# Attention 2: the norm's mean in another PSUM bank and earlier, and two queues in another order

## The chip, the cores and the metric

The kernel runs on all 8 cores of one Trainium2 chip. Each core has 8 of the 64 sequences and shares nothing with the others. A core has TensorE (PE), VectorE (DVE), ScalarE (ACT), GpSimd (POOL) and SyncE (SP), which here only issues transfers. Each engine runs its own queue in order, and they meet through semaphores. The metric is the device time in microseconds of the slowest core; lower is better.

## What is computed

A sequence has 144 tokens of 256 features: 16 from an image's patches, 128 of text. Three layers follow each other; the change lies in the second.

```python
h = concat([tok(x), txt])                     # embedding
h = h + attn1(layernorm(h))                   # 16 heads, full softmax, fc, + its own input
y = layernorm(h)
y = y + attn2(rmsnorm(y, w_ln1))              # latent keys, RoPE, causal, 16 heads
h = h + (y + moe(rmsnorm(y, w_ln2)))          # 8 experts, top 2, and a shared one

def layernorm(x):  m = mean(x);  return (x - m) / sqrt(var(x) + eps)
def attn2(x):
    q = x @ Wq;  latent, k_rope = split(x @ Wkva)     # per head 32 nope + 32 rope
    q = [q_nope, rope(q_rope)];  k = [latent @ Wkvb, rope(k_rope)]
    att = softmax(mask(q @ k.T) / 8);  return (att @ v) @ Wo
```

## The kernel before

A core takes its 8 sequences (`seqs`; T is 144, P is 128) one after another through attention 1, then through attention 2, and then all 1152 tokens in three chunks of 384 through nine experts. Features lie on the partitions, two tiles of 128. The order on each engine is written out by hand: for each engine a loop over `s`, whose body calls the steps. `A` is attention 1, `B` attention 2, `M` the experts. Everything below is about B's loop.

Period `s` of this loop works on three sequences at once: the softmax of `s`, the projections of `n = s + 1`, and the norms of `m = s + 2`.

- **Norms of m.** `add_tiles` (GpSimd, L1199) adds the two feature tiles into `xs`; `mean` (TensorE, L837) is a matmul of `xs` with a matrix of 1/256 into PSUM bank 7; `centre` (VectorE, L1015) subtracts it, into `xc`; `square` (ScalarE, L1110), `add_squares` (GpSimd, L1204), `var` (TensorE, L845, also bank 7), `inv_std` (ScalarE, L1115 and L1118) give `rstd`; `rms_terms` (VectorE, L1020 and L1022), `inv_mean_square` (ScalarE, L1123 and L1125) and `rms_norm` (VectorE, L1027 and L1031) give `xr`, the input of the projections. `layer_norm` (GpSimd, L1210) makes `x1`, which the residual adds; `rstd` is a single buffer, so the next `rstd` waits for it, and it waits for the `x2` of two sequences before, as `x1` has two buffers.
- **Projections of n.** `project_rope` (L875) starts the period on TensorE, `rope_raw` (ScalarE, L1141 and L1142) copies it to `raw`, `project_nope` (L858) follows. The rotation is `turn` (a shuffle, L1047), `times_sin` (L1053) and `rotate` (L1059) on VectorE and `times_cos` (L1215) on GpSimd. `nope_high` (ScalarE, L1132 and L1135, semaphore `qnh`), `nope_low` (VectorE, L1039), `rope_short` and `rope_high` (ScalarE, L1147 and L1152) and `rope_low` (GpSimd, L1221) split the queries into high and low parts. `stack` sends these four by 16 DMAs from SyncE's queue (L804) into `b_stacks`, four each in the order `qnh`, rope high, nope low, rope low. `keys_low` is GpSimd's L1226.
- **Softmax of s.** `cast` (ScalarE, L1160, four of them, and `cast_rem`, L1164) makes short copies of the stacked queries once all 16 DMAs have landed. `scores` 0 to 3 (TensorE, L901 and L904, banks 0 and 1 in turn) feed `maxima` (VectorE, L1069); `split_max` (L1083, the CAST, and L1085) makes `nmax_parts` of them; `turn_max` (TensorE, L929, bank 7) and `max_rows` (ScalarE, L1170) turn it; `scores_t` 0 to 3 (TensorE, L938 to L944, banks 4 and 5) make the transposed scores, with the maximum taken off; `exps` (ScalarE, L1176) the exponentials, and `weigh` (TensorE, L968 and L971) the weighted values. `scores_t_rem` (L954 to L959), `exps_rem` (L1184 and L1185) and `weigh_rem` (L985) do the last 16 queries.
- **Output of s - 1.** `weighed_out` and `weighed_rem_out` (VectorE, L1092 and L1098, semaphore `oz`) bring it to `ouz`; `inv_sums` (ScalarE, L1191 and L1193) and `divide` (GpSimd, L1232) give `ot`; `project_out` (TensorE, L996, bank 6) and `residual` (VectorE, L1104) give `x2`.

ScalarE also turns two experts' weights per period from s=1 on (L1582 and L1583), and VectorE their low parts (L1476 and L1477). In s=2 GpSimd clears and loads the experts' rows (`load_rows`, L1365 and L1368). In s=6 and s=7 the norms of the experts' chunks take the place of B's: `M.square` (L1562), `M.add_squares` (L1613), `M.mean_square` (TensorE, L1397), `M.norm_low` (GpSimd, L1618), `M.add_residuals` (GpSimd, L1623), which adds `x2` to `h` for the final sum. In the experts, `M.hidden_low` (GpSimd, L1629) comes once per expert.

In the printed parts `sem[...]` counts what is done, `wait_ge` waits for a count, and `need` waits only where the count is above zero.

## Time and profile before

| | us |
|---|---|
| three runs | 420.04, 418.97, 420.30; median 420.04 |
| the profiled execution, its own time | 418.99 |
| its span, slowest core (core 3) | 417.2 |
| spans of the 8 cores | 415.2 to 417.2 |
| busy of core 3: PE, DVE, ACT, POOL | 362.3, 243.3, 226.2, 163.9 |
| B's loop on core 3 (first to last copy to `ouz`) | about 153 to 314 |

All rows below are of core 3. The profile's page gives shares of the whole span, which mixes three stages. The windows give busy time in a stretch; the chain of waits follows the work that ended last backwards; the timeline lists instructions by start. A busy TensorE row is the time in which some matmul was under way, with the matmuls' ends modelled, and neighbours overlap by about 0.1 us.

### The profile page before, as it was taken

To read this page: it belongs to the slowest core of one execution; us is meant where nothing else is said; L and a number is where in the kernel's file an instruction comes from. 1 tells how busy PE (TensorE), PEld (TensorE's weight loads), DVE (VectorE), ACT (ScalarE), POOL (GpSimd) and SP (SyncE) were. 2 spreads that over 40 slices of the span, in tenths; PEclk is the share of its full clock that TensorE was granted. 3 is DMA by queue.
4 is the path that set the end of the run, shared out by engine and by line. 5 is a ranking of instruction groups with operands and counts; after the bars stand their busy time and mean duration, and the time that the engine had idled before them with its cause. 6 is when DMAs were issued, how large, how long until landed. Compare 5 with 4: busy or idle time off the path is not lost.

```text
span 417.2 us, 9937 instructions; the slowest of 8 cores (415.2 to 417.2 us)
## 1 busy us (share of the span) xinstructions
PE 362.3 (87%) x3776; PEld 310.0 (74%) x3776; DVE 243.3 (58%) x679; ACT 226.2 (54%) x513; POOL 163.9 (39%) x193
## 2 busy tenths in 40 slices
PE   4477589888898788999999899998799999999996
PEld 4465467676675567878787778776678989998996
DVE  5163679888888828456575757563642443544433
ACT  1154166768756645567676767676554453343331
POOL 2255345565433516251715242433402633442331
PEclk9596599999999789999999999999989999999999
DMA  7968855644550222434333332313000000100101
GB/s 174 302 145 175 159 165 131 134 109 89 111 133 0 51 66 61 97 108 121 78 120 81 113 85 70 90 26 96 19 2 2 2 0 2 38 2 0 39 1 38
DMA packets 22527, 33.73 MB, mean 81 GB/s; under 512 B 5916, under 2 KB 14012, under 8 KB 22480
## 3 DMA queue, kind: packets, MB, share of 16 engines
q1 hardware_dynamic: 20896, 31.84, 30.0%
q0 software_dynamic: 864, 0.85, 1.6%
q8 instruction: 30, 0.49, 0.5%
q10 hardware_dynamic: 720, 0.41, 0.5%
q14 instruction: 17, 0.14, 0.1%
HBM read 18.54 MB, written 5.90 MB: 59 GB/s over the span
## 4 chain that ended last, share of the span: by engine, by line
PE 41%; issue 17%; DVE 14%; ACT 12%; POOL 12%; DMA 2%; ACTq 0%; POOLq 0%; DVEq 0%
PE psum L1433 10%; PE psum L1458 5%; PE psum L996 3%; DMA e_pos<-in_pos 2%; POOL b_roped_lo L1221 2%; PE psum L450 2%; ACT b_stack_b L1160 2%; PE psum L330 2%; DVE m_up L1476 1%; POOL a_rest L633 1%; POOL b_x L1210 1%; PE psum L875 1%; PE psum L968 1%; POOL a_part L639 1%; ACT b_rz L1191 1%
## 5 line engine op out<-in xcount | busy, mean ns | idle before, releaser
L1433 PE MATMUL psum<-m_xn,m_up 128*128 128x384 f32 x324 | 61.5, 339 | 0.0
L1433 PEld LDWEIGHTS psum<-m_xn,m_up 128*128 128x128 f32 x324 | 56.2, 188 | 0.9 <-issue 0.6
L1629 POOL TENSOR_TENSOR m_hidden<-m_hidden,m_hidden 128x384 fp32r<-128x384 f32 x26 | 26.9, 1034 | 57.8 <-ACT m_hidden L1608 57.8
L1608 ACT ACTIVATE m_hidden<-m_hidden 128x384 fp32r<-128x384 f32 x26 | 13.6, 525 | 46.8 <-DVE m_hidden L1544 41.0
L1541 DVE TENSOR_TENSOR m_gated<-psum,m_silu 128x384 f32<-128x384 f32 x23 | 12.8, 558 | 40.2 <-PE psum L1433 25.8
L1215 POOL TENSOR_TENSOR b_with_cos<-b_raw,b_rope_cos 128x720 f32<-128x720 f32 x8 | 13.7, 1714 | 56.2 <-ACT b_raw L1142 56.2
L1458 PE MATMUL psum<-m_hidden,m_down 128*128 128x384 f32 x156 | 31.2, 336 | 0.0
L592 ACT ACTIVATE a_prob<-psum 128x576 f32<-128x576 f32 x32 | 20.8, 649 | 14.6 <-PE psum L420 14.2
L330 PE MATMUL psum<-a_xn,a_wqk 128*128 128x144 f32 x128 | 22.9, 336 | 5.4 <-DVE a_xn L465 3.1
L1458 PEld LDWEIGHTS psum<-m_hidden,m_down 128*128 128x128 f32 x156 | 27.5, 188 | 0.0
L495 DVE TENSOR_REDUCE a_nmax<-psum 128x4 f32<-128x576 f32 x32 | 24.1, 754 | 3.7 <-PE psum L377 3.1
L330 PEld LDWEIGHTS psum<-a_xn,a_wqk 128*128 128x128 f32 x128 | 20.1, 225 | 7.0 <-issue 4.6
L1232 POOL TENSOR_TENSOR b_ot<-b_ouz,b_rz 128x576 f32<-128x576 f32 x8 | 14.7, 1843 | 26.1 <-ACT b_rz L1193 26.1
L1176 ACT ACTIVATE b_prob<-psum 128x512 f32<-128x512 f32 x32 | 18.9, 591 | 9.2 <-PE psum L944 9.2
L1069 DVE TENSOR_REDUCE b_nmax<-psum 128x4 f32<-128x512 f32 x32 | 21.2, 681 | 2.2 <-PE psum L904 2.1
L875 PE MATMUL psum<-b_xr,b_wq_rope 128*128 128x144 f32 x128 | 17.8, 292 | 2.6 <-DVE b_xr L1031 2.1
L633 POOL TENSOR_TENSOR a_rest<-a_qk,a_part 128x288 f32<-128x288 f32 x16 | 11.8, 738 | 20.8 <-ACT a_part L572 20.8
L1160 ACT ACTIVATE b_stack_b<-b_stacks 128x512 bf16<-128x512 f32 x32 | 18.2, 616 | 2.2 <-DMA b_stacks<-b_roped_lo 2.2
L939 PE MATMUL psum<-b_stacks,b_roped_hi 128*128 128x512 f32 x32 | 19.3, 603 | 0.0
L875 PEld LDWEIGHTS psum<-b_xr,b_wq_rope 128*128 128x128 f32 x128 | 16.1, 190 | 3.9 <-DVE b_xr L1031 3.2
L858 PE MATMUL psum<-b_xr,b_wq_nope 128*128 128x144 f32 x128 | 17.5, 290 | 1.2 <-ACT a_probrem L593 0.8
L1601 ACT ACTIVATE m_silu<-psum 128x384 f32<-128x384 f32 x27 | 13.1, 486 | 9.9 <-PE psum L1433 9.8
(249 smaller groups left out, 1002.0 us busy)
## 6 DMA issues: line engine op xcount, KB each, us to landing
a_stacks<-a_spill SPq DMA_DIRECT2D x48, 144.0 KB, 3.8
a_spill<-a_part SPq DMA_DIRECT2D x32, 144.0 KB, 2.8
b_stacks<-b_nope SPq DMA_DIRECT2D x64, 72.0 KB, 2.0
b_stacks<-b_roped_hi SPq DMA_DIRECT2D x32, 72.0 KB, 2.0
b_stacks<-b_roped_lo SPq DMA_DIRECT2D x32, 72.0 KB, 2.1
m_raw_up<-in_up SPq DMA_DIRECT2D x4, 512.0 KB, 4.5
m_raw_down<-in_down SPq DMA_DIRECT2D x4, 256.0 KB, 4.5
h<-in_txt SPq DMA_DIRECT2D x2, 448.0 KB, 7.3
```

The lines of the kernel that those rows point to most:

```text
L330: mm = pe.matmul(ps[:, qk_bank(n, which), t * T:(t + 1) * T], wqk[:, k, 2 * which + t, :], xn[n % STAGES][:, k, :], start=(k == 0), stop=( ...
L495: dve.tensor_reduce(nmax[:, 0, HPG * g:HPG * g + HPG].rearrange("p (b j) -> p b j", b=2), two_heads(b).rearrange("p b (j k) -> p b j k", j ...
L592: act.activation(prob[g % 2][:].rearrange("p (b j) q -> p b (j q)", b=2), two_heads(b), ACT.Exp, scale=HD1 ** -0.5)
L858: mm = pe.matmul(ps[:, first_bank(n) + g // 2, (g % 2) * T:(g % 2 + 1) * T], wq_nope[:, k, g, :], xr[:, k, :], start=(k == 0), stop=(k == ...
L875: mm = pe.matmul(ps[:, first_bank(n) + g // 3, (g % 3) * T:(g % 3 + 1) * T], w, xr[:, k, :], start=(k == 0), stop=(k == DT - 1))
L939: pe.matmul(b, roped_hi[p][:, GROUPS, 0:P], q, start=False, stop=False)
L1069: dve.tensor_reduce(nmax[:, HPG * G:HPG * G + HPG], ps[:, G % 2, :].rearrange("p (m k) -> p m k", m=HPG), AX.X, ALU.max, negate=True).then ...
L1160: act.activation(stack_b[:, own, :], places(p)[:, own, 0:P].bitcast(F32), ACT.Copy).then_inc(sem["cast"], 1)
L1176: act.activation(prob_of(s, G)[:], ps[:, 4 + G % 2, :].rearrange("p (m q) -> p m q", m=HPG), ACT.Exp, scale=0.125).then_inc(sem["exp"], 1)
L1433: mm = pe.matmul(gu[b][w][:, 0:width], up_parts[a][:, i, k, w, :], xn_parts[p][x][:, k, :], start=(j == 0 and k == 0), stop=(j == 2 and k ...
L1458: mm = pe.matmul(y[t][:, 0:width], down_parts[a][:, i, t * P:(t + 1) * P], hidden_parts[b][x][:], start=(i == 0 and j == 0), stop=(i == AL ...
L1629: pool.tensor_tensor(hidden_parts[b][1][:], hidden[b][:], hidden_parts[b][0][:].bitcast(F32), ALU.subtract).then_inc(sem["lo"], 1)
```

## The change

Nothing is computed otherwise, and no instruction is added; only places, one bank and waits change. `times_sin` stays on VectorE.

- The mean of sequences 2 to 7 goes to bank 6, in front of the output projection that uses the same bank, and it is issued between scores 1 and scores 2. It waits for `oz`, that is for the bank's last reader. The projection waits for `centre`, which reads the mean. `var` now takes the mean's old place, between `scores_t` 0 and 1.
- VectorE: `centre` goes from behind the residual to behind the second maximum, ahead of `nope_low`.
- ScalarE: casts 2 and 3 go ahead of `inv_sums`; `square` ahead of `max_rows`; `inv_std` ahead of exps 1, `inv_mean_square` ahead of exps 2.
- GpSimd: `add_tiles` first; `layer_norm` behind `rope_low` and `add_squares`; `M.add_residuals` of chunk 0 out of s=7 and into the experts, behind `hidden_low` 2.

```diff
--- before.py
+++ after.py
@@ -825,6 +825,10 @@
...
 
+    def mean_bank(n):
+
+        return 7 if n < 2 else 6
+
     def mean(pe, n):
@@ -832,9 +836,12 @@
...
             pe.wait_ge(sem["nb"], 1)
+        elif n == 2:
+            pe.wait_ge(first_sem["nt"], PAIRS * seqs)
+            pe.wait_ge(first_sem["vout"], seqs)
         else:
-            pe.wait_ge(sem["nt"], n - 1)
-        pe.matmul(ps[:, 7, 0:T], ones_avg[:], xs[:], start=True, stop=True).then_inc(sem["mean"], 1)
+            pe.wait_ge(sem["oz"], n - 2)
+        pe.matmul(ps[:, mean_bank(n), 0:T], ones_avg[:], xs[:], start=True, stop=True).then_inc(sem["mean"], 1)
 
@@ -842,6 +849,8 @@
...
             pe.wait_ge(first_sem["h1"], seqs - 4 + n)
+        else:
+            pe.wait_ge(sem["nt"], n - 1)
         pe.matmul(ps[:, 7, 0:T], ones_avg[:], sqs[:], start=True, stop=True).then_inc(sem["var"], 1)
@@ -992,6 +1001,7 @@
...
             pe.wait_ge(sem["oz"], s + 1)
+            pe.wait_ge(sem["xc"], min(s + 4, seqs))
         for G in range(GROUPS):
@@ -1012,7 +1022,7 @@
...
         need(dve, sem["x1"], n - 1)
-        dve.tensor_tensor(xc[n % 2][:], h[:, :, n, :], spread(ps[:, 7, 0:T], 1, DT), ALU.subtract).then_inc(sem["xc"], 1)
+        dve.tensor_tensor(xc[n % 2][:], h[:, :, n, :], spread(ps[:, mean_bank(n), 0:T], 1, DT), ALU.subtract).then_inc(sem["xc"], 1)
 
@@ -2002,12 +2012,15 @@
...
                     B.scores(pe, s, p, 1)
+                    if m < seqs:
+                        B.mean(pe, m)
                     B.scores(pe, s, p, 2)
...
                     if s == 0:
+                        pe.wait_ge(b_sem["xc"], m + 1)
                         A.fc(pe, last, None, 0)
@@ -2015,17 +2028,15 @@
...
                     if m < seqs:
-                        B.mean(pe, m)
+                        B.var(pe, m)
                     elif s == last:
...
                     B.scores_t(pe, s, p, 2)
-                    if m < seqs:
-                        B.var(pe, m)
-                    elif n < seqs:
+                    if n == last:
                         M.mean_square(pe, 0)
-                    else:
+                    elif s == last:
                         M.mean_square(pe, 1)
@@ -2152,6 +2163,8 @@
...
                     B.maxima(dve, s, 1)
+                    if m < seqs:
+                        B.centre(dve, m)
                     if n < seqs:
@@ -2165,7 +2178,6 @@
...
                     if m < seqs:
-                        B.centre(dve, m)
                         B.rms_terms(dve, m)
@@ -2269,30 +2281,30 @@
...
                         B.rope_raw(act, n)
+                    B.cast(act, s, p, 2)
+                    B.cast(act, s, p, 3)
                     if s > 0:
                         B.inv_sums(act, s - 1)
-                    B.cast(act, s, p, 2)
-                    B.cast(act, s, p, 3)
                     B.cast_rem(act, s, p)
...
                         B.rope_high(act, n, 1 - p)
+                    if m < seqs:
+                        B.square(act, m)
                     B.max_rows(act, s)
...
                     if m < seqs:
-                        B.square(act, m)
+                        B.inv_std(act, m)
                     else:
...
                     if m < seqs:
-                        B.inv_std(act, m)
+                        B.inv_mean_square(act, m)
                     elif s == last:
...
                     B.exps(act, s, 2)
-                    if m < seqs:
-                        B.inv_mean_square(act, m)
-                    else:
+                    if m >= seqs:
                         M.inv_rms(act, s + 2 - seqs)
@@ -2394,29 +2406,28 @@
...
                     n, m, p = s + 1, s + 2, s % 2
+                    if m < seqs:
+                        B.add_tiles(pool, m)
                     if n < seqs:
...
                         B.divide(pool, s - 1)
-                    if m < seqs:
-                        B.add_tiles(pool, m)
                     if s == 2:
...
                         M.norm_low(pool, 0, 0)
-                        M.add_residuals(pool, 0)
-                    if n < seqs:
-                        B.layer_norm(pool, n, 1 - p)
+                    if n < seqs:
                         B.rope_low(pool, n, 1 - p)
...
                         B.add_squares(pool, m)
-                    else:
+                    if n < seqs:
+                        B.layer_norm(pool, n, 1 - p)
+                        B.keys_low(pool, n, 1 - p)
+                    if m >= seqs:
                         M.add_squares(pool, s + 2 - seqs)
-                    if n < seqs:
-                        B.keys_low(pool, n, 1 - p)
                 B.divide(pool, last)
@@ -2424,6 +2435,8 @@
...
                         M.hidden_low(pool, c, p, i)
+                        if c == 0 and i == 2:
+                            M.add_residuals(pool, 0)
                         if i == 1 and c + 2 < chunks:
...
                         if c + 1 < chunks:
```

GpSimd's queue in period s=3, before, from the divide to the next period's product with the cosine (`b_ot` is the divide, `b_x` is `layer_norm`, `b_sqs` is `add_squares`, `b_xs` is `add_tiles`):

```order
L1232 TENSOR_TENSOR b_ot<-b_ouz,b_rz 128x576
L1199 TENSOR_TENSOR b_xs<-h 128x144
L1210 TENSOR_TENSOR b_x<-b_xc,b_rstd 128x288
L1221 TENSOR_TENSOR b_roped_lo<-b_roped,b_roped_b 128x720
L1204 TENSOR_TENSOR b_sqs<-b_sq 128x144
L1226 TENSOR_TENSOR b_keys_b<-b_roped,b_roped_b 128x144
L1215 TENSOR_TENSOR b_with_cos<-b_raw,b_rope_cos 128x720
```

And in the changed kernel:

```order
L1242 TENSOR_TENSOR b_ot<-b_ouz,b_rz 128x576
L1231 TENSOR_TENSOR b_roped_lo<-b_roped,b_roped_b 128x720
L1214 TENSOR_TENSOR b_sqs<-b_sq 128x144
L1220 TENSOR_TENSOR b_x<-b_xc,b_rstd 128x288
L1236 TENSOR_TENSOR b_keys_b<-b_roped,b_roped_b 128x144
L1209 TENSOR_TENSOR b_xs<-h 128x144
L1225 TENSOR_TENSOR b_with_cos<-b_raw,b_rope_cos 128x720
```

`b_x`, which waits for the residual, stood ahead of the other two and now stands behind them.

ScalarE's queue in period s=2 before, from the copies to `raw` to the short rope (`b_rz` is `inv_sums`, `b_stack_b` the casts, `b_nope` is `qnh`):

```order
L1141 ACTIVATE b_raw<-psum 128x432
L1142 ACTIVATE b_raw<-psum 128x288
L1191 ACTIVATE b_rz<-b_ouz 128x576
L1193 ACTIVATE b_rz<-b_rz 128x576
L1160 ACTIVATE b_stack_b<-b_stacks 128x512 x2
L1164 ACTIVATE b_stack_rem<-b_stacks 128x256
L1132 ACTIVATE b_nope_b<-psum 128x288 x2
L1135 ACTIVATE b_nope<-b_nope_b 128x576
L1147 ACTIVATE b_roped_b<-b_roped 128x720
```

And in the changed kernel:

```order
L1151 ACTIVATE b_raw<-psum 128x432
L1152 ACTIVATE b_raw<-psum 128x288
L1170 ACTIVATE b_stack_b<-b_stacks 128x512 x2
L1201 ACTIVATE b_rz<-b_ouz 128x576
L1203 ACTIVATE b_rz<-b_rz 128x576
L1174 ACTIVATE b_stack_rem<-b_stacks 128x256
L1142 ACTIVATE b_nope_b<-psum 128x288 x2
L1145 ACTIVATE b_nope<-b_nope_b 128x576
L1157 ACTIVATE b_roped_b<-b_roped 128x720
```

The pair of casts has passed `inv_sums`; the seven behind follow in the old order.

ScalarE further on, from `max_rows` on, before (`b_prob` are the exps, `b_ln_var` and `b_rstd` `inv_std`, `b_ln_rms` and `b_inv_rms` `inv_mean_square`):

```order
L1170 ACTIVATE b_nt<-psum 128x128
L1176 ACTIVATE b_prob<-psum 128x512
L1110 ACTIVATE b_sq<-b_xc 128x288
L1176 ACTIVATE b_prob<-psum 128x512
L1115 ACTIVATE b_ln_var<-psum,eps 128x144
L1118 ACTIVATE b_rstd<-b_ln_var 128x144
L1176 ACTIVATE b_prob<-psum 128x512
L1123 ACTIVATE b_ln_rms<-b_norm_b,eps 128x144
L1125 ACTIVATE b_inv_rms<-b_ln_rms 128x144
L1176 ACTIVATE b_prob<-psum 128x512
```

And in the changed kernel:

```order
L1120 ACTIVATE b_sq<-b_xc 128x288
L1180 ACTIVATE b_nt<-psum 128x128
L1186 ACTIVATE b_prob<-psum 128x512
L1125 ACTIVATE b_ln_var<-psum,eps 128x144
L1128 ACTIVATE b_rstd<-b_ln_var 128x144
L1186 ACTIVATE b_prob<-psum 128x512
L1133 ACTIVATE b_ln_rms<-b_norm_b,eps 128x144
L1135 ACTIVATE b_inv_rms<-b_ln_rms 128x144
L1186 ACTIVATE b_prob<-psum 128x512 x2
L1194 ACTIVATE b_prob_q<-psum 128x256
```

`b_sq` is ahead of `b_nt`, and each norm step stands one exponential earlier.

## Rows read from the trace of the kernel before

**Rows 1.** Windows (columns in the first line), the loop's window 211 to 231:

```profile
core 3: us, PE busy (x) PEld busy (x) DVE busy (x) ACT busy (x) POOL busy (x), PEclk, DMA share, GB/s
...
211.00:231.00 20.00, 18.76 (x235) 15.64 (x235) 12.29 (x29) 14.20 (x30) 7.33 (x7) 1.00 0.34 97
```

**Rows 2.** Chain of waits, 200 to 208: start us, us, engine and line, count:

```profile
200.47 0.83 DVE b_nope L1039 x2
...
201.97 2.06 PE psum L996 x16
...
204.67 0.79 POOL b_x L1210
205.46 1.51 POOL b_roped_lo L1221
206.97 0.45 POOL b_sqs L1204
...
207.47 0.51 PE psum L845 x2
```

**Rows 3.** Timeline, TensorE, s=2 (start, duration, operation, [idle before <-releaser]):

```profile
191.15 0.39 PE L875 MATMUL psum<-b_xr,b_wq_rope 128*128 128x144 f32 x1 [0.35 <-DVE b_xr L1031]
...
199.06 0.39 PE L901 MATMUL psum<-b_masks,ident 128*128 128x512 bf16 x1 [0.30 <-ACT b_stack_b L1160]
...
204.83 0.46 PE L837 MATMUL psum<-b_xs,ones_avg 128*128 128x144 f32 x2
...
207.91 0.32 PE L968 MATMUL psum<-b_prob,b_v 128*32 128x128 f32 x4
```

**Rows 4.** Timeline, ScalarE, s=2, and the last period's copy to raw:

```profile
190.83 0.38 ACT L1184 ACTIVATE b_prob_q<-psum 128x256 f32<-128x256 f32 x1 [0.28 <-PE psum L959]
...
194.88 0.41 ACT L1142 ACTIVATE b_raw<-psum 128x288 f32<-128x288 f32 x1
197.09 0.68 ACT L1191 ACTIVATE b_rz<-b_ouz 128x576 f32<-128x576 f32 x1 [1.80 <-DVE b_ouz L1098]
...
198.40 1.13 ACT L1160 ACTIVATE b_stack_b<-b_stacks 128x512 bf16<-128x512 f32 x2
...
200.47 0.68 ACT L1135 ACTIVATE b_nope<-b_nope_b 128x576 fp32r<-128x576 bf16 x1
...
276.36 0.41 ACT L1142 ACTIVATE b_raw<-psum 128x288 f32<-128x288 f32 x1
```

**Rows 5.** Timeline, SyncE's DMA queue, s=2:

```profile
201.23 2.37 SPq L804 DMA_DIRECT2D b_stacks<-b_nope  x4
...
209.46 2.44 SPq L804 DMA_DIRECT2D b_stacks<-b_roped_lo  x4
```

**Rows 6.** Timeline, VectorE: the CAST of s=0, and two rows of s=2:

```profile
163.77 0.18 DVE L1083 CAST b_nmax_parts<-b_nmax 128x18 bf16<-128x18 f32 x1
...
199.22 0.67 DVE L1069 TENSOR_REDUCE b_nmax<-psum 128x4 f32<-128x512 f32 x1
...
202.88 0.18 DVE L1083 CAST b_nmax_parts<-b_nmax 128x18 bf16<-128x18 f32 x1
```

**Rows 7.** Timeline, GpSimd, s=2:

```profile
198.57 1.99 POOL L1232 TENSOR_TENSOR b_ot<-b_ouz,b_rz 128x576 f32<-128x576 f32 x1 [1.49 <-ACT b_rz L1193]
...
202.91 0.57 POOL L1368 DMA_DIRECT2D m_expert_rows<-in_expert_rows  x1 [0.30 <-POOL m_comb_rows L1365]
```

**Rows 8.** Timeline, ScalarE, the first cast behind s=0's transfers:

```profile
172.63 1.15 ACT L1160 ACTIVATE b_stack_b<-b_stacks 128x512 bf16<-128x512 f32 x2 [0.97 <-DMA b_stacks<-b_roped_lo]
```

**Rows 9.** Timeline, TensorE, s=6, the experts' first mean square:

```profile
289.45 0.91 PE L1397 MATMUL psum<-m_sq,ones_avg 128*128 128x384 f32 x2 [1.17 <-POOL m_sq L1613]
```

**Rows 10.** Timeline, VectorE, GpSimd and TensorE, s=7:

```profile
300.54 1.84 DVE L1083 CAST b_nmax_parts<-b_nmax 128x18 bf16<-128x18 f32 x1
300.55 1.80 POOL L1623 TENSOR_TENSOR h<-h,x 128x768 f32<-128x768 f32 x1
...
302.65 0.23 PE L929 MATMUL psum<-ident,b_nmax_parts 128*128 128x128 bf16 x1 [0.86 <-DVE b_nmax_parts L1085]
```

## The prediction

> **What bounds the kernel now.** I read the windows first, to see whether TensorE has room; then the chain of waits through one period of the second attention's loop, to see what comes last; then the rows of each engine in that period, to lay out its successor by hand. All rows are of core 3, the slowest. Period s=2 begins when the queries of sequence 3 reach ScalarE's copy to `raw`, which ends at 194.88 + 0.41 = 195.29 [rows 4]. The same copy for sequence 7 ends at 276.77, four periods later: 20.4 us each.
>
> In the window 211 to 231 TensorE is busy 18.76 of 20 us, at a granted clock of 1.00 [rows 1]. So about 1.2 us of a period is visible idle time, and no change of order can win much more, except where TensorE's isolated matmuls overlap their neighbours again.
>
> The chain shows why it idles [rows 2]. It runs through `nope_low` on VectorE at 200.47, then TensorE's output projection (201.97, 2.06 us). Then it leaves TensorE: the residual, `layer_norm` on GpSimd (204.67), `rope_low` (205.46, 1.51 us), and only then `add_squares` (206.97, 0.45 us) and the variance matmul (207.47). The small sum of squares stands behind two operations it doesn't need. TensorE waits visibly for 0.33 us there, and again 0.35 us at 191.15 for `xr`; ahead of scores 2 it waits 0.30 us for a ScalarE cast [rows 3].
>
> A second loop runs nearly level. `qnh` (the copy at 200.47) opens SyncE's queue at 201.23; its 16 issues take until 209.46 + 2.44 = 211.90 [rows 4, 5]. ScalarE's next cast needs their landing. In s=0 it waits 0.97 us for that landing [rows 8]. A gain on TensorE alone would end there, so `qnh` has to come earlier too.
>
> **The change, part by part**, with s=2's clock readings.
>
> *Casts ahead of `inv_sums`.* ScalarE stands idle from 195.29 to 197.09, waiting for VectorE's `ouz` [rows 4]. The casts 2 and 3 (1.13 us as a pair) move into that hole. Everything behind them moves up by the 1.04 us between the starts at 198.40 and 199.44: `nope_high`, `qnh` (ends 201.15, now 200.1), `rope_short`. The divide's input `rz` isn't moved. SyncE's queue so starts 1.04 us earlier, which shortens the second loop by the same.
>
> *Mean and `centre`.* The mean matmul (0.46 us for its two passes, a slot of 0.30) leaves the place at 204.83 and goes ahead of scores 2. TensorE would have idled there: scores 2 needs the first maximum (about 198.5), and scores 3 the second, which ends at 199.22 + 0.67 = 199.89 [rows 3, 6]. Cost nothing, since that maximum is the cover; without it, 0.30 us. `centre` (0.46 us) follows the second maximum on VectorE. `nope_low` behind it then starts at about 200.2, where it now starts at 200.47, because its input comes 1.04 us earlier. So from `nope_low` to the output projection the period gains 0.2, not 1.04. The projection's new wait for `centre` is met 1.5 us before. ScalarE's `square` falls into its idle time ahead of `max_rows`.
>
> *GpSimd's order.* `rope_low` needs `rope_b`, ready at 201.85 and now 1.04 earlier. GpSimd: divide to 200.56 [rows 7], `rope_low` 200.9 to 202.4, `add_squares` to 202.9, and `layer_norm` when the residual is there. The sum of squares is ready 1.7 us before TensorE can use it.
>
> *Variance in the mean's old slot.* The gap of 0.33 and the separate slot up to `weigh` at 207.91 (0.44) vanish; with the overlap between neighbours that is 0.84. With the 0.2 above, `weigh` starts at 206.87: **1.04 us earlier**. `inv_std` now stands ahead of exps 1 on ScalarE. The variance ends at about 205.1 and exps 0 at 205.4, so it doesn't wait; exps 1 ends at 206.6, just before `weigh` needs it. `rstd` also waits for `layer_norm` (205.2), 0.6 us of margin. `xr` comes at 209.7, before TensorE is through with `scores_t_rem`; the wait of 0.35 goes, but ScalarE's queue from `prob_q` (190.83) to `raw` (195.29) is the next limit and keeps its 4.46 us [rows 4]. Hence the period gains 1.04, not 1.4.
>
> *By period.* s=0: the casts move nothing, because there is no `inv_sums` between them. `centre` makes VectorE 0.4 us late. Its CAST (163.77, 0.18 us [rows 6]) then meets `layer_norm` on GpSimd. I take TensorE 0.4 us later, which the wait of 0.97 for the transfers [rows 8] covers: 0. s=1, 3, 4, 5: 4 x 1.04 = 4.2. s=2 has `load_rows` on GpSimd: its DMA issue is at 202.91, 0.57 us [rows 7], and moves up only 0.5, so `rope_low` ends at 204.6 and the variance comes 0.5 late: 0.5. s=6: TensorE waits 1.17 us for the sum of squares of the experts' first chunk [rows 9]; `rope_low` (1.5 us) no longer stands ahead of it: 0.8, where the square itself becomes the last. s=7: the CAST takes 1.84 us in place of 0.18, beginning with GpSimd's `add_residuals` (300.55, 1.80 us), and TensorE waits 0.86 us [rows 10]. `add_residuals` moves to the experts; `norm_low` and a `rz` that is now 1.0 late hold part of it: 0.7. In the experts' first chunk the moved 1.80 us lie between `hidden_low` 2 and 3, needed one expert later: 0, with 1.8 as the far bound. **Sum: 4.2 + 0.5 + 0.8 + 0.7 = 6.2 us.**
>
> **A row and a rule that speak against it.** VectorE's CAST of 18 columns takes 0.18 us in s=0 [rows 6], 1.84 in s=7, ending as `add_residuals` ends [rows 10]. So a GpSimd operation in front holds it whole, even a back-to-back successor. The new order puts `rope_low` and `add_squares` just ahead of the CAST of every period (202.88 [rows 6], then 202.6). I have `add_squares` run from 202.4 to 202.9, so the CAST ends 0.3 late, and TensorE asks for it only at 203.6. The Trainium skill ("SBUF — State Buffer", on the shared port pair) states an exclusive lock, held for a whole instruction. By that rule the traces agree, and a lock met at every period would make the third rival true.
>
> **Rivals.**
> 1. *The transfers take over.* For: SyncE's 16 issues and landing fill about 12 us of each period, and the cast waits 0.97 in s=0 [rows 5, 8]. Against: their start moves with `qnh`. If they give back half of each period's gain, 3.1 remain: **416.6**.
> 2. *The reorder doesn't shorten the loop.* The mean comes early, but VectorE with `centre` ahead of `nope_low` uses up the ScalarE gain, and only the visible 0.33 at the variance goes: six times 0.33 = 2.0, or less: at most **417.8**, down to no change.
> 3. *Slower: the CAST is held in every period.* If GpSimd's `rope_low` starts later than I have it, up to 1.7 us, its 1.5 us and the 0.5 of `add_squares` hold the CAST until 204.6. Against the 203.6 of TensorE, and with exps waiting on it, that costs 1.4 us in six periods, 8.4 - 6.2 = 2.2 above before: **421.9**. It decides from `rope_low` ending 0.7 us later than 202.4. For: s=7's row. Against: `rope_b` leads GpSimd in every period by more than that.
> 4. *More.* The isolated matmuls overlap fully, and the stalls of s=6 and s=7 vanish whole (1.17 + 0.86 against 1.5 taken) and s=2 gains as the others: 6.2 + 0.5 + 0.5 + 1.8 for the 0.3 us per period of the `xr` wait: 9.0, **410.8**.
>
> **How the numbers follow.** The profiled execution took 418.99 us with a span of 417.2; its result by the sum is 412.8. The three runs have a median of 420.04, and a mean of 419.8; the changed kernel will be timed like them, so I start from 419.8: 413.6, rounded to **413.5**. Chances: forecast 0.64 (its own range 412 to 415.5), rival 1 0.13, rival 2 0.09 (a third of it within 0.3%), rival 3 0.07, rival 4 0.07. The range leaves out rival 3 and half of rival 2: 410.8 to 417.2. A measurement of this kernel tells about 0.3% (1.3 us) from no change. Faster 0.87, same 0.06, slower 0.07.
>
> **What would show it.** Right: the copies to `raw` 19.3 us apart in s=1 and s=3 to 5; the variance matmul without a wait, behind the first transposed scores; casts 2 and 3 right behind `raw`; SyncE's first issue 1 us earlier after `raw`. A wait of TensorE for `nmax_parts`, or CAST rows over 0.5 us, is rival 3. A ScalarE cast that waits 0.5 us for `b_stacks` in most periods is rival 1. `nope_low` starting no earlier after `raw` is rival 2. The whole is wrong if the second attention's loop ends less than 4 us earlier.

## The result, and the profile after

| | before | after |
|---|---|---|
| median of four runs, us | 419.69 (418.97 to 420.30) | 413.92 (412.38 to 413.98) |
| ratio, 95% interval | | 0.9856 (0.9835 to 0.9878) |
| profiled execution, us | 418.99 | 413.95 |
| spans of the 8 cores, us; their median | 415.2 to 417.2; 416.2 | 408.9 to 412.1; 410.7 |

The change saves 5.8 us, against the 6.2 of the forecast's sum. The sum is nearly right, but one of its terms has the wrong sign. Here and below a kernel's time is the median of its runs, without those that fell into the chip's slower state.

The cleanest measure of the loop is the time from one copy to `raw` to the next, on ScalarE. The table gives, in us, the median of the 8 cores of each kernel's profiled execution. The last stretch goes from the seventh copy to `max_rows` of s=7. Below, these are called the periods.

| kernel | s=0 | s=1 | s=2 | s=3 | s=4 | s=5 | s=6, s=7 | loop, sum |
|---|---|---|---|---|---|---|---|---|
| before | 17.93 | 20.49 | 20.17 | 20.25 | 20.33 | 20.37 | 26.59 | 146.1 |
| after | 17.88 | 19.22 | 20.69 | 19.30 | 19.28 | 19.00 | 25.07 | 140.4 |
| difference | -0.05 | -1.27 | +0.52 | -0.95 | -1.05 | -1.37 | -1.52 | -5.7 |

The whole gain lies here: up to the first copy of this loop the two kernels differ by 0.2 us, and what follows it takes the same (from `max_rows` of s=7 to the experts' first `m_silu` 12.96 and 12.93 us, from there to their last 91.9 in both). The rows of after are again of core 3, though it is the shortest of the eight there (408.9 us); core 2 is the longest (412.1) and is read at the end of this section. Lines of the helpers are 7 to 10 higher than before, so the copy to `raw` is L1152, the CAST L1093, the variance L854.

**A normal period, s=3.** ScalarE first: `prob_q` of the period before, the copy to `raw`, the casts, `inv_sums`, `qnh`; then SyncE's first issue.

```profile
209.87 0.38 ACT L1194 ACTIVATE b_prob_q<-psum 128x256 f32<-128x256 f32 x1 [0.34 <-PE psum L968]
...
213.93 0.41 ACT L1152 ACTIVATE b_raw<-psum 128x288 f32<-128x288 f32 x1
214.22 1.15 ACT L1170 ACTIVATE b_stack_b<-b_stacks 128x512 bf16<-128x512 f32 x2
216.14 0.68 ACT L1201 ACTIVATE b_rz<-b_ouz 128x576 f32<-128x576 f32 x1 [0.78 <-DVE b_ouz L1108]
...
218.48 0.68 ACT L1145 ACTIVATE b_nope<-b_nope_b 128x576 fp32r<-128x576 bf16 x1
```

```profile
219.25 2.37 SPq L804 DMA_DIRECT2D b_stacks<-b_nope  x4
```

The copy to `raw` ends at 214.34. The two casts fill the hole in front of `inv_sums`, which still begins 1.80 us behind the copy, as in [rows 4]. The copy to `qnh` begins 4.14 us behind `raw`; before it was 5.18 [rows 4]. SyncE's first issue comes after 4.91 us in place of 5.94 [rows 5]. These are 1.04 and 1.03 us earlier, as predicted. From `prob_q` to the end of `raw` ScalarE takes 4.47 us, before 4.46.

TensorE in the same period: scores 3, the output projection, the variance, `weigh`; then the output projection of before, in s=2.

```profile
219.09 0.38 PE L910 MATMUL psum<-b_masks,ident 128*128 128x512 bf16 x1 [0.59 <-DVE b_nmax L1079]
...
220.56 1.72 PE L1006 MATMUL psum<-b_ot,b_wo 128*128 128x144 f32 x12
...
223.57 0.46 PE L854 MATMUL psum<-b_sqs,ones_avg 128*128 128x144 f32 x2
...
225.82 0.43 PE L977 MATMUL psum<-b_prob,b_v 128*32 128x128 f32 x8
```

```profile
201.81 2.21 PE L996 MATMUL psum<-b_ot,b_wo 128*128 128x144 f32 x16
```

The output projection begins 6.22 us behind `raw`, before 6.52: 0.30 earlier. The variance has no wait left (before 0.33), and `weigh` begins 11.48 us behind `raw`, before 12.62 [rows 3, 4]: 1.14 earlier. One wait is left, 0.59 us ahead of scores 3, for VectorE's second maximum. In 211 to 231 TensorE is busy 19.31 us, before 18.76 [rows 1]:

```profile
211.00:231.00 20.00, 19.31 (x246) 16.56 (x245) 12.78 (x30) 15.07 (x33) 7.37 (x7) 1.00 0.36 99
```

**The period that lost, s=2.** GpSimd (the DMA issue of `load_rows`, `rope_low`, `add_squares`, then the latter two in s=3), VectorE (the CAST and the rest of `split_max`, `nope_low` and the CAST of s=3) and TensorE:

```profile
200.84 0.57 POOL L1378 DMA_DIRECT2D m_expert_rows<-in_expert_rows  x1 [0.30 <-POOL m_comb_rows L1375]
201.42 1.56 POOL L1231 TENSOR_TENSOR b_roped_lo<-b_roped,b_roped_b 128x720 fp32r<-128x720 f32 x1
202.93 0.49 POOL L1214 TENSOR_TENSOR b_sqs<-b_sq 128x144 f32<-128x144 f32 x1
...
219.93 1.55 POOL L1231 TENSOR_TENSOR b_roped_lo<-b_roped,b_roped_b 128x720 fp32r<-128x720 f32 x1 [0.32 <-ACT b_roped_b L1157]
221.44 0.49 POOL L1214 TENSOR_TENSOR b_sqs<-b_sq 128x144 f32<-128x144 f32 x1
```

```profile
200.97 2.06 DVE L1093 CAST b_nmax_parts<-b_nmax 128x18 bf16<-128x18 f32 x1
203.06 0.40 DVE L1095 TENSOR_TENSOR b_nmax_parts<-b_nmax,b_nmax_parts 128x18 bf16<-128x18 f32 x1
...
219.23 0.80 DVE L1049 TENSOR_TENSOR b_nope<-psum,b_nope_b 128x288 fp32r<-128x288 f32 x2
...
221.63 0.33 DVE L1093 CAST b_nmax_parts<-b_nmax 128x18 bf16<-128x18 f32 x1
```

```profile
203.52 0.23 PE L938 MATMUL psum<-ident,b_nmax_parts 128*128 128x128 bf16 x1 [1.42 <-DVE b_nmax_parts L1095]
...
204.58 0.46 PE L854 MATMUL psum<-b_sqs,ones_avg 128*128 128x144 f32 x2
```

The CAST takes 2.06 us and ends at 203.03, as `rope_low` ends (202.98). The rest of `split_max` takes 0.40 in place of 0.18 and ends as `add_squares` ends. TensorE stands for 1.42 us. In s=3 the CAST meets only the end of `add_squares` and takes 0.33. The projection for the next sequence (209.68) doesn't wait for `xr` any more.

**s=6 and s=7**, TensorE (the experts' mean square; scores 0 and 2; the output projection), then the CAST and GpSimd's divide and `norm_low`:

```profile
283.31 0.91 PE L1407 MATMUL psum<-m_sq,ones_avg 128*128 128x384 f32 x2 [0.67 <-POOL m_sq L1623]
...
289.60 0.39 PE L910 MATMUL psum<-b_masks,ident 128*128 128x512 bf16 x1 [0.89 <-ACT b_stack_b L1170]
...
291.32 0.38 PE L910 MATMUL psum<-b_masks,ident 128*128 128x512 bf16 x1 [0.21 <-DVE b_nmax L1079]
...
293.93 2.23 PE L1006 MATMUL psum<-b_ot,b_wo 128*128 128x144 f32 x16 [0.62 <-POOL b_ot L1242]
```

```profile
293.93 1.75 DVE L1093 CAST b_nmax_parts<-b_nmax 128x18 bf16<-128x18 f32 x1
...
292.47 1.40 POOL L1242 TENSOR_TENSOR b_ot<-b_ouz,b_rz 128x576 f32<-128x576 f32 x1 [9.21 <-ACT b_rz L1203]
293.83 1.81 POOL L1628 TENSOR_TENSOR m_xn<-m_xn,m_xn 128x768 fp32r<-128x768 f32 x1
```

The mean square waits 0.67 us, before 1.17 [rows 9]. The CAST is held nearly as long as before (1.75, before 1.84 [rows 10]), now by `norm_low`; TensorE no longer waits behind it, but 0.62 us for the late divide.

**The transfers, on all cores.** Two casts on core 2, behind the transfers of s=3 and of s=5:

```profile
233.16 1.15 ACT L1170 ACTIVATE b_stack_b<-b_stacks 128x512 bf16<-128x512 f32 x2 [0.58 <-DMA b_stacks<-b_roped_lo]
...
271.54 1.15 ACT L1170 ACTIVATE b_stack_b<-b_stacks 128x512 bf16<-128x512 f32 x2 [1.10 <-DMA b_stacks<-b_roped_lo]
```

The cores differ by these waits. In s=3 no cast waits on cores 3, 5 and 7, and the period is 19.03 to 19.10 us; on cores 0 and 2 it waits 0.56 and 0.58, and the period is 19.68 and 19.73. Core 2's loop takes 142.8 us, core 3's 140.0. But the waits are hardly new: summed over s=1 to 5 they are 1.2 us per core (mean of the eight), before 1.1, most of it in s=5.

### The profile page after: what moved, and what is told of

It is laid out like the page before. It is cut to its first block, busy times and chain, and to the rows that moved or that the text cites. A ratio compares the mean times of both kernels' runs of the same rounds, so it can differ in the third digit from the quotient of the medians.

```text
span 412.1 us, 9938 instructions; the slowest of 8 cores (408.9 to 412.1 us)
## 1 busy us (share of the span) xinstructions
PE 359.8 (87%) x3776; PEld 310.0 (75%) x3776; DVE 244.7 (59%) x679; ACT 225.6 (55%) x513; POOL 164.3 (40%) x193
## 4 chain that ended last, share of the span: by engine, by line
PE 41%; issue 16%; DVE 15%; POOL 8%; ACT 7%; DMA 6%; SPq 6%; POOLq 0%; DVEq 0%; ACTq 0%
PE psum L1443 10%; PE psum L1468 5%; DMA a_spill<-a_part 4%; PE psum L1006 3%; SPq L804 3%; DMA h<-in_txt 2%; DVE b_nmax L1079 2%; PE psum L947 2%; PE psum L953 2%; PE psum L948 2%; PE psum L949 2%; PE psum L450 1%; DVE m_up L1486 1%; SPq L250 1%; PE psum L884 1%
## 5 line engine op out<-in xcount | busy, mean ns | idle before, releaser
L1170 ACT ACTIVATE b_stack_b<-b_stacks 128x512 bf16<-128x512 f32 x32 | 18.2, 624 | 4.1 <-DMA b_stacks<-b_roped_lo 4.1
L1102 DVE COPY b_ouz<-psum 128x512 f32<-128x512 f32 x16 | 10.9, 684 | 15.1 <-PE psum L980 15.1
L1006 PE MATMUL psum<-b_ot,b_wo 128*128 128x144 f32 x128 | 17.7, 292 | 1.1 <-POOL b_ot L1242 1.1
```

What stands on the lines that cost most here:

```text
L1006: mm = pe.matmul(ps[:, 6, t * T:(t + 1) * T], wo[:, G, t * P:(t + 1) * P], ot[:, G, :], start=(G == 0), stop=(G == GROUPS - 1))
L1170: act.activation(stack_b[:, own, :], places(p)[:, own, 0:P].bitcast(F32), ACT.Copy).then_inc(sem["cast"], 1)
```

## The experiments

The periods of all of them, medians of 8 cores as above, with the CASTs of core 3 in s=1 to 5:

| kernel | s=0 | s=1 | s=2 | s=3 | s=4 | s=5 | s=6, s=7 | loop | CAST |
|---|---|---|---|---|---|---|---|---|---|
| e1_rows_later | 17.88 | 19.19 | 19.06 | 19.14 | 19.42 | 19.60 | 25.10 | 139.4 | 0.34 to 0.35 |
| e5_issue_apart | 18.04 | 19.16 | 19.62 | 19.09 | 19.18 | 19.17 | 25.12 | 139.4 | 0.18 in s=2 |
| e2_norm_first | 18.08 | 23.45 | 23.26 | 22.48 | 22.47 | 22.41 | 25.98 | 158.1 | 0.18 |
| e4_casts_alone | 17.93 | 20.28 | 19.85 | 19.85 | 19.86 | 19.30 | 27.22 | 144.3 | 0.18; 0.43 in s=2 |
| e3_casts_back | 18.24 | 20.34 | 20.67 | 19.87 | 20.08 | 20.28 | 25.48 | 145.0 | 0.63; 1.76 in s=2 |
| e8_residuals_back | 18.12 | 19.17 | 20.68 | 19.23 | 19.23 | 19.15 | 26.93 | 142.5 | 0.35; 2.06 in s=2 |
| e7_max_first | 18.13 | 19.64 | 19.50 | 19.52 | 19.50 | 19.27 | 25.57 | 141.1 | 0.26 |
| e9_raw_first | 18.22 | 18.17 | 18.19 | 18.20 | 18.19 | 18.12 | 25.61 | 134.7 | 0.29 to 0.34 |
| e12, the same | 18.22 | 18.18 | 18.19 | 18.21 | 18.19 | 18.13 | 25.74 | 134.9 | 0.28 to 0.34 |
| e11_raw_low_first | 18.23 | 18.15 | 18.15 | 18.16 | 18.15 | 18.10 | 25.91 | 134.9 | 0.29 to 0.34 |
| e13_raw_only | 18.16 | 19.92 | 19.65 | 19.64 | 19.65 | 19.63 | 26.62 | 143.3 | 0.18 |

**What held the CAST in s=2.** The theory: `rope_low`, right behind `load_rows`. First, move `load_rows` behind the norms (on after):

```diff
-                    if s == 2:
-                        pool.wait_ge(a_sem["h1"], seqs)
-                        M.load_rows(pool)
...
                         B.keys_low(pool, n, 1 - p)
+                    if s == 2:
+                        pool.wait_ge(a_sem["h1"], seqs)
+                        M.load_rows(pool)
```

> The changed kernel, with load_rows (clearing and loading the experts' rows, GpSimd, s=2) moved behind keys_low of the same period. In the changed kernel period s=2 takes 20.7 us between the copies to raw, where s=3 to s=5 take 19.0 to 19.3, and VectorE's CAST takes 2.06 us there instead of 0.33. Theory: rope_low, pushed late by load_rows, meets the CAST and holds it whole; then with load_rows behind, the CAST takes 0.2 to 0.4 us, period s=2 takes 19.2 us and the kernel 412.4 us (1.5 less than the changed kernel's 413.9). Rival: s=2 is long for load_rows' own DMA or its memory clears, wherever they stand; then the period keeps 20 us or more, or the next one grows, and the time stays at 413.5 or above.

Measured: s=2 falls from 20.69 to 19.06, like its neighbours, and the CAST is no longer held. Of these 1.6 us 1.0 is left at the loop's end, since s=4 and s=5 come out longer: the casts' waits for the transfers, summed over s=1 to 5, grow from 1.2 to 1.8 us (mean of the eight cores). The time is 413.40 us, ratio to before 0.9838 (0.9813 to 0.9863), an interval that overlaps that of after. So the cause is settled by the period and its CAST, the net gain in the time isn't.

Second, leave `load_rows` where it is and let only `rope_low` wait until the CAST is done (on after):

```diff
                     if n < seqs:
+                        if s == 2:
+                            pool.wait_ge(b_sem["nm1"], s + 1)
                         B.rope_low(pool, n, 1 - p)
```

> The changed kernel, with load_rows where it is, and in s=2 alone rope_low held back until VectorE's CAST is done (a wait of GpSimd for its count). It tells what held the CAST for 2.06 us in s=2: it began at 202.06, while GpSimd issued its DMA (201.93 to 202.50), and ended with rope_low (202.51 to 204.07). Theory 1: rope_low alone holds it; the CAST then takes 0.18 to 0.35 us. Theory 2: the DMA's issue on GpSimd holds it too, and rope_low only took over; the CAST then takes about 0.6 us, till the issue is done. Either way period s=2 falls from 20.7 to about 19.7, as rope_low and add_squares follow late.

The clock readings in this expectation are of core 2. Measured on core 3, the DMA issue, `rope_low`, the CAST:

```profile
201.78 0.57 POOL L1378 DMA_DIRECT2D m_expert_rows<-in_expert_rows  x1 [0.29 <-POOL m_comb_rows L1375]
202.36 1.57 POOL L1231 TENSOR_TENSOR b_roped_lo<-b_roped,b_roped_b 128x720 fp32r<-128x720 f32 x1
...
201.91 0.18 DVE L1093 CAST b_nmax_parts<-b_nmax 128x18 bf16<-128x18 f32 x1
```

The CAST begins 0.13 us behind the start of the DMA issue, exactly as in after, and takes 0.18. So the DMA issue doesn't hold it; `rope_low` does. s=2 is 19.62; one run took 412.83 us.

**Which part carries the gain.** `layer_norm` back ahead of `rope_low` and `add_squares` (on after):

```diff
                     if n < seqs:
+                        B.layer_norm(pool, n, 1 - p)
                         B.rope_low(pool, n, 1 - p)
...
-                        B.layer_norm(pool, n, 1 - p)
```

> The changed kernel, with layer_norm back ahead of rope_low and add_squares on GpSimd; all else as changed. Theory (GpSimd's order is what lets the variance move up): add_squares then ends about 3.6 us after TensorE's output projection (0.8 + 1.6 + 0.5 and the residual's 0.5), the variance stands 2.6 us late between transposed scores 0 and 1, and exps 1 waits behind inv_std; six periods at +2.6 give 413.9 + 14 = 428, slower than before. The CASTs are free of GpSimd and take 0.18 us, and period s=2 is no longer than the others. Rival (the order on GpSimd matters little, the casts do the work): at most +0.4 per period, 416.5.

Measured: 431.1 us, ratio 1.0257 (1.0224 to 1.0291), 2.6% slower than before. GpSimd and TensorE in s=3:

```profile
231.11 0.79 POOL L1220 TENSOR_TENSOR b_x<-b_xc,b_rstd 128x288 f32<-128x288 f32 x1 [3.79 <-DVE x L1114]
...
233.90 0.51 PE L854 MATMUL psum<-b_sqs,ones_avg 128*128 128x144 f32 x2 [2.46 <-POOL b_sqs L1214]
```

The variance in its new, earlier place waits 2.46 us, because the sum of squares again stands behind the residual. The earlier place is worth something only with GpSimd's new order; without it the change would be a loss of 11 us. It cost more than expected (431 against 428).

The casts alone, on before:

```diff
-                    if s > 0:
-                        B.inv_sums(act, s - 1)
                     B.cast(act, s, p, 2)
                     B.cast(act, s, p, 3)
+                    if s > 0:
+                        B.inv_sums(act, s - 1)
```

> The kernel before, with only casts 2 and 3 moved ahead of inv_sums. Theory: nope_low comes 0.6 us earlier, with it the output projection, the residual and GpSimd's chain to the variance: -0.6 us in six periods, 419.7 - 3.6 = 416.1. Rival (the transfers and the casts are no limit while the variance is): no change, 419.5. Together with the run that has the casts back and the rest changed, it tells whether the two parts add up or need each other.

Measured: 417.33 us, ratio 0.9930 (0.9905 to 0.9955); the loop loses 1.8 us. TensorE's waits in s=3:

```profile
229.08 0.51 PE L845 MATMUL psum<-b_sqs,ones_avg 128*128 128x144 f32 x2 [0.35 <-POOL b_sqs L1204]
232.94 2.23 PE L875 MATMUL psum<-b_xr,b_wq_rope 128*128 128x144 f32 x16 [0.36 <-DVE b_xr L1031]
```

The two waits of [rows 3] stand as before. What the casts alone take away is the wait for the transfers: in s=1 to 5 no cast waits for them on any core, and s=5, where before waits 0.5 to 1.7 us, gains most (1.07). And the other way round, after with the casts back behind `inv_sums` (the same lines, reversed):

> The changed kernel, with inv_sums back ahead of casts 2 and 3 on ScalarE. Theory: everything behind comes 1.04 us later on ScalarE; nope_low then waits for ScalarE by about 0.3 more than before the change did for centre, and SyncE's transfers start 1.04 us later, which the next period's casts wait for: +0.7 to 1.0 in each of six periods (s=1 to s=6), 418.5 (417.5 to 420). Rival (the variance's place is the whole gain): +0.2 per period, 415.

Measured: 418.88 us, ratio 0.9961 (0.9936 to 0.9985); the loop loses 1.1 us against before. Core 3's three casts that wait for the transfers, and TensorE in s=3:

```profile
172.49 1.15 ACT L1170 ACTIVATE b_stack_b<-b_stacks 128x512 bf16<-128x512 f32 x2 [0.62 <-DMA b_stacks<-b_roped_lo]
192.68 1.15 ACT L1170 ACTIVATE b_stack_b<-b_stacks 128x512 bf16<-128x512 f32 x2 [0.49 <-DMA b_stacks<-b_roped_lo]
272.69 1.15 ACT L1170 ACTIVATE b_stack_b<-b_stacks 128x512 bf16<-128x512 f32 x2 [1.04 <-DMA b_stacks<-b_roped_lo]
...
219.15 0.39 PE L910 MATMUL psum<-b_masks,ident 128*128 128x512 bf16 x1 [0.54 <-ACT b_stack_b L1170]
```

With all the new places but the late casts, the transfers' loop takes over in part. The casts' waits for it, summed over s=1 to 5, are 3.0 us (mean of the eight cores) against 1.2 in after. On core 3 none waits in s=2 to 4; there the late `qnh` costs by itself, as `nope_low` begins 5.18 us behind `raw`, as before, and `weigh` 12.01. In the loop, casts alone gain 1.8, the rest alone 1.1, both 5.7. (The 1.1 is the gain of s=6 and s=7; in s=1 to 5 the rest alone gains 0.4, the casts alone 2.5, both 4.1.) The reading that fits is two loops of nearly equal length, where shortening one shows only as far as the other lets it.

**s=7.** `add_residuals` back in s=7 (on after):

```diff
                         M.norm_low(pool, 0, 0)
+                        M.add_residuals(pool, 0)
...
-                        if c == 0 and i == 2:
-                            M.add_residuals(pool, 0)
```

> The changed kernel, with add_residuals of the first chunk back in s=7, behind norm_low. Theory: the CAST of s=7 waits for norm_low (1.75 us, as in the changed kernel) and then for add_residuals as well, 3.5 us in all; TensorE's turn of the maxima comes about 1.6 us later: 26.7 us from the last copy to raw to the last copy to nt, in place of 25.1. Rival: the CAST gets in between the two, and nothing changes (25.1).

Measured: s=6 and s=7 take 26.93 against 25.07, one run 416.67 us. VectorE, GpSimd (`norm_low`, `add_residuals`) and TensorE:

```profile
294.56 1.74 DVE L1093 CAST b_nmax_parts<-b_nmax 128x18 bf16<-128x18 f32 x1
296.33 1.72 DVE L1095 TENSOR_TENSOR b_nmax_parts<-b_nmax,b_nmax_parts 128x18 bf16<-128x18 f32 x1
...
294.46 1.81 POOL L1628 TENSOR_TENSOR m_xn<-m_xn,m_xn 128x768 fp32r<-128x768 f32 x1
296.22 1.80 POOL L1633 TENSOR_TENSOR h<-h,x 128x768 f32<-128x768 f32 x1
...
298.11 0.23 PE L938 MATMUL psum<-ident,b_nmax_parts 128*128 128x128 bf16 x1 [1.33 <-DVE b_nmax_parts L1095]
```

The price came as expected, not its form. The CAST is free when `norm_low` ends, and the next VectorE instruction is then held by `add_residuals`: each GpSimd operation holds one instruction. Moving `add_residuals` is so worth 1.9 us next to the other edits.

**What bounds after.** Three candidates: the transfers, VectorE's order, ScalarE's queue from `prob_q` to `raw`. First VectorE's order, with `load_rows` moved as in e1: the second maximum ahead of `rotate`, `nope_low` ahead of `centre`.

```diff
                     B.maxima(dve, s, 0)
+                    B.maxima(dve, s, 1)
                     if n < seqs:
                         B.rotate(dve, n, 1 - p)
-                    B.maxima(dve, s, 1)
+                        B.nope_low(dve, n)
                     if m < seqs:
                         B.centre(dve, m)
-                    if n < seqs:
-                        B.nope_low(dve, n)
```

> load_rows later, as in the run before, and on VectorE the second maximum ahead of rotate, and nope_low ahead of centre. TensorE waits 0.59 us in every period of the changed kernel for that maximum, ahead of scores 3. Theory (the transfers are now the limit: about 4.9 us from raw to SyncE's first issue, 12.3 to the landing, 2.1 for two casts and the copy to raw, together 19.2, which is the period): the wait goes, but ScalarE's casts wait for b_stacks instead in most periods; periods stay at 19.1 to 19.6, time 413.2 (412.3 to 414). Rival (TensorE is the limit): 0.4 less in each of six periods, 411.

Measured: periods of 19.5 and two runs of 414.04 and 414.94 us, ratio 0.9858 (0.9790 to 0.9927): slower periods than e1's, and neither theory's picture, as no cast of core 3 waits for a transfer in s=1 to 4. VectorE's `rotate`, GpSimd's divide and TensorE in s=4:

```profile
239.30 1.74 DVE L1069 TENSOR_TENSOR b_roped<-b_swapped,b_with_cos 128x720 f32<-128x720 f32 x1
...
238.86 1.41 POOL L1242 TENSOR_TENSOR b_ot<-b_ouz,b_rz 128x576 f32<-128x576 f32 x1 [1.49 <-ACT b_rz L1203]
...
241.83 0.63 PE L895 MATMUL psum<-ident_f,b_raw 128*128 128x32 f32 x4 [1.05 <-DVE b_nope L1049]
```

`rotate` now begins inside the divide and takes 1.74 us in place of 0.89; `nope_low` behind it is late, and TensorE waits 1.05 us for it.

Then ScalarE's queue, on e1: the copy to `raw` ahead of casts 0 and 1.

```diff
-                    B.cast(act, s, p, 0)
-                    B.cast(act, s, p, 1)
                     if n < seqs:
                         B.rope_raw(act, n)
+                    B.cast(act, s, p, 0)
+                    B.cast(act, s, p, 1)
```

> load_rows later, and on ScalarE the copy to raw ahead of casts 0 and 1. Both closed chains of a period, the transfers' and ScalarE's own from prob_q to raw, run through these two casts (1.15 us) ahead of raw. Theory: raw comes 1.0 us earlier after the weights' copies, since TensorE's projection is done by then; scores 0 is asked for by TensorE no earlier than now, so the later casts cost nothing; nope_high and SyncE's issues come 1.0 earlier after that, and the period falls from 19.2 to about 18.4, where TensorE is busy all the time: 6 x 0.8 = 4.8 below 413.3: 408.5 (407.5 to 410). Rival (TensorE's other waits, for the second maximum above all, make up for it): 412.

Two runs took 407.30 and 406.07 us. The kernel was run again for its time:

> The kernel of e9_raw_first again, for its time: the changed kernel with load_rows behind the norms and ScalarE's copy to raw ahead of casts 0 and 1. Its copies to raw were 18.12 to 18.22 us apart, against 19.0 to 19.6 in e1_rows_later. Theory (ScalarE's queue from prob_q to raw was what closed the loop): 407 us, 6.5 less than e1_rows_later, ratio 0.970. Rival (the one profile was a lucky one): 410 or more.

Measured: 407.74 us (406.32 to 408.51, six runs), ratio to before 0.9672 (0.9624 to 0.9719). TensorE's window, and ScalarE from `prob_q` to `raw`, from s=3 to s=4:

```profile
211.00:231.00 20.00, 19.95 (x256) 17.37 (x254) 14.20 (x34) 15.81 (x35) 8.35 (x8) 1.00 0.39 108
```

```profile
224.79 0.38 ACT L1194 ACTIVATE b_prob_q<-psum 128x256 f32<-128x256 f32 x1 [0.35 <-PE psum L968]
...
227.80 0.41 ACT L1152 ACTIVATE b_raw<-psum 128x288 f32<-128x288 f32 x1
```

From `prob_q` to the end of `raw` are now 3.42 us, 1.05 less than in after, and the period falls from between 19.0 and 19.6 (e1) to 18.2: TensorE is busy 19.95 of 20 us. The edit shortens the transfers' loop as well, since SyncE's first issue follows `raw`: in s=1 to 5 no cast waits for them any more on any core (e1: 1.8 us in sum). So of the 5.5 us that s=1 to 5 gain over e1, up to 1.8 are those waits. In periods where e1 had none, as s=3 on core 3 (19.04), 0.8 us is gained all the same. This version beats both kernels. On top of it, `nope_low` ahead of `centre`:

> e9_raw_first with nope_low ahead of centre on VectorE. nope_low (0.81 us) was ready before centre (0.43 us) and its output opens a group of transfers. Theory (in e9 TensorE is full, periods 18.2, and centre then comes 0.8 us later, still ahead of the output projection): same as e9_raw_first, 407. Rival (transfers still bound it): 0.4 us a period less, 404.5.

Measured: periods of 18.15, 408.67 us (405.72 to 410.62), ratio 0.9687 (0.9626 to 0.9747): no difference from e12, as expected where TensorE is full.

Last, the same edit on before alone:

> The kernel before, with one edit: the copy to raw ahead of casts 0 and 1 (2.2 us of ScalarE). Theory 1 (after was bound by ScalarE's queue from prob_q to raw, but before was bound as much by TensorE's chain with the mean and the variance in it, and by the start of the transfers): little of the 6.5 us that the same edit gives behind the change, periods 19.8 to 20.2, 418 us. Theory 2 (ScalarE's queue bound before as well, so the edit gives by itself what it gives there): periods 19.2, 413 us.

Measured: 416.31 us, ratio 0.9875 (0.9819 to 0.9930), periods of 19.65. TensorE's waits in s=3:

```profile
227.39 0.51 PE L845 MATMUL psum<-b_sqs,ones_avg 128*128 128x144 f32 x2 [0.33 <-POOL b_sqs L1204]
231.24 2.23 PE L875 MATMUL psum<-b_xr,b_wq_rope 128*128 128x144 f32 x16 [0.35 <-DVE b_xr L1031]
```

Between the theories: the loop gains 2.8 us (146.1 to 143.3) where behind the change it gains 4.5 (e1 139.4, e12 134.9). These sums leave out that the loop's first copy itself now stands earlier. From the copy ahead of the loop (sequence 0) to the loop's end the gains are 4.0 (176.9 to 172.9) and 5.2 (170.1 to 164.9). So the edit gives about three quarters by itself. The waits for the variance and for `xr` stand untouched, and the change takes both away.

## Why the prediction came out as it did

- *Casts into ScalarE's idle time, 1.04 us.* Right: 1.04 at `qnh`, 1.03 at SyncE's first issue.
- *Mean at no cost, `nope_low` only 0.3 earlier.* Right: it begins 4.89 us behind `raw`, against 4.9 worked out and 5.18 before. The output projection gained 0.30 where 0.2 was taken.
- *Variance in the mean's slot, 0.84.* Right: the wait vanished, and from the projection to `weigh` 0.84 was gained. With the 0.30 ahead of it that is 1.14, against 1.04.
- *ScalarE's `prob_q` to `raw` as the next limit.* Right where no cast waits for the transfers: it takes 4.47 us in after, and with it shortened by 1.05 such a period fell by 0.8, to where TensorE is full. Where a cast does wait, that wait comes on top.
- *s=1, 3, 4, 5: 4.2 us.* Measured 4.64 (81.44 to 76.80). *s=0: nothing.* Measured 0.05, and as told: the CAST took 0.41, `weigh` came 0.50 us later, and the wait for the transfers fell from 0.97 to 0.49.
- *s=2: 0.5 gained.* **This step failed**: 0.52 lost, 1.0 us off. The prediction had `rope_low` end at 204.6, which is 9.3 us behind `raw`; it ended 9.33 behind. From there it went wrong. It charged the delay to the variance, which in fact waited for nothing, and didn't put the CAST of s=2 beside the same `rope_low`. The CAST took 2.06 us and TensorE stood 1.42. The prediction's own third rival named the mechanism and its point, `rope_low` 0.7 us later than worked out for a normal period; in this one period `load_rows` makes it 2.2 us later (9.33 against 7.14 behind `raw`). e5 shows `rope_low` as the holder.
- *s=6 and s=7: 0.8 + 0.7.* The sum was right (1.52), its parts weren't. On core 3 the mean square's wait fell by 0.50, not 0.8. Of the 0.86 behind the CAST 0.62 came back as a wait for the divide. Another 0.47 is at the waits ahead of the scores: 0.89 + 0.21 against 0.74 + 0.83, a term that wasn't in the sum. These are 1.21 of the 1.34 us that core 3 gained there. e8 puts the price of `add_residuals` at 1.9 once the others are in.
- *`add_residuals` in the experts: 0.* Right: from the first to the last `m_silu`, where it now lies, 91.9 us before and after, and on core 6 TensorE's waits in the experts are the same within 0.02.
- *The rivals.* The transfers didn't take over: their waits in s=1 to 5 are 1.2 us per core, before 1.1, and on core 3 two casts wait, 0.49 in s=0 and 0.69 in s=5. Without the earlier `qnh` these waits are 3.0 (e3). In after's profile the core with the most of them is also the last. The held CAST came in one period of six, not in all.
- *The total.* It is near in part by offset: the four normal periods gave 0.4 us more than forecast, s=2 1.0 less.

On the shared port: the row of s=2 says that a GpSimd operation of 1.56 us holds an 18-column CAST to its end, and those of e8 that it is let through between two such operations. The Trainium skill ("SBUF — State Buffer", on the shared port pair) states a lock held for one whole instruction; these traces agree, with 2.06, 1.74 and 1.72 us. The prediction took from [rows 10] that a back-to-back successor holds the CAST too. There it did, but there the CAST began 0.01 us before `add_residuals`, when the operation ahead was all but done. In e8 the CAST began 1.7 us before the change from one operation to the next, and the successor didn't hold it. Why the two differ no run here tests; the 0.01 us is too short to say which of the two asked first.

## What to carry to other kernels

When a step is moved on GpSimd, lay it beside VectorE's short operations on SBUF in every period, the odd one with a one-time load above all: an instruction of 0.2 us can cost the length of a GpSimd operation. Where two loops are level, edits must be priced together: here they gave 1.8 and 1.1 us alone and 5.7 together. After such a change, walk the queue that is now the longest once more; one reordering of two casts and a copy was worth another 5.7 us (e1 413.40, e12 407.74). And read the slowest core as well as the one at hand: the waits for transfers differed from core to core.

## What the runs showed of the hardware that was not expected

- The CAST of s=2 began 0.45 us before `rope_low`'s row starts (200.97 and 201.42), needed 0.18, and was still held; with `rope_low` kept back by a semaphore, and the same DMA issue beside it, it took 0.18. So an operation queued behind a DMA issue on GpSimd can hold VectorE before its own row begins. That it takes the port at that earlier time is the reading that fits both rows, and no run shows it directly.
- VectorE's operations with an operand in PSUM weren't held in the rows read: in the s=2 of e5 the third and fourth maximum took 1.28 us beside the MEMSETs, and `nope_low` 0.82 beside the divide's end and a MEMSET, as elsewhere. A MEMSET does hold the CAST: in e4's s=2 it took 0.43 us and ended with one (last two rows below). What was held in these rows had all its operands in SBUF: the CAST, L1095 and `rotate`. It goes both ways: where `rotate` comes first it takes 0.90 us and the divide behind it 1.99 (e5), and where the divide comes first it takes 1.41 and `rotate` 1.74 (e7):

```profile
197.72 0.90 DVE L1069 TENSOR_TENSOR b_roped<-b_swapped,b_with_cos 128x720 f32<-128x720 f32 x1
...
197.90 1.99 POOL L1242 TENSOR_TENSOR b_ot<-b_ouz,b_rz 128x576 f32<-128x576 f32 x1 [1.50 <-ACT b_rz L1203]
```

```profile
204.31 0.43 DVE L1083 CAST b_nmax_parts<-b_nmax 128x18 bf16<-128x18 f32 x1
...
203.94 0.78 POOL L1365 MEMSET m_comb_rows<- 128x384 f32 x2
```
